# A third expert tile gathered by 0/1 products, and idle matmuls ahead of two products, in a vision tower with routed experts

### What does this kernel compute?

```python
logits = x @ gate_w + gate_b
probs = softmax(logits)
topv, topi = top_k(probs, K)                  # K = 2 of E = 8 experts
topv = topv / sum(topv)
comb = sum(topv[..., None] * one_hot(topi, E), axis=2)
h = gelu(einsum('bnd,edf->bnef', x, w1) + b1) # D = 192, F = 768
y = einsum('bnef,efd->bned', h, w2) + b2
ffn_out = einsum('bne,bned->bnd', comb, y)
spec_out = clip(feats) @ out_w + out_b        # feats: a recurrence along the tokens
out = layernorm(x + ffn_out + bk_scale * spec_out)
```

### What was edited?

NEAR becomes 3. The 0/1 matrices stay in two buffers, so the third is written over the first once the first product has read it. Its writing stands in VectorE's program before the combine weights; its weights' copy stays in the later loop. One idle matmul goes ahead of the wait for the rank product's input, and three ahead of the first `pick_rows`; there the wait for the second-layer weights (`d_w2`) is moved too. Their results are not used. The input table `route` grows by 128 columns.

```diff
-NEAR = 2
+NEAR = 3
...
-        oh = arena[:, S * XW:S * XW + NEAR * NT * P].rearrange("p (i t s) -> p i t s", i=NEAR, t=NT)
+        oh = arena[:, S * XW:S * XW + 2 * NT * P].rearrange("p (i t s) -> p i t s", i=2, t=NT)
...
             for i in range(1, NEAR):
+                if i >= 2:
+                    dve.wait_ge(xg_mm, i - 1)
                 for t in range(NT):
-                    own(nc.vector.tensor_scalar(oh[:, i, t, :], column[i], slot_f[:, 1, t:t + 1], None, ALU.is_equal))
+                    own(nc.vector.tensor_scalar(oh[:, i % 2, t, :], column[i], slot_f[:, 1, t:t + 1], None, ALU.is_equal))
                 dve.wait_ge(v_done, n)
                 for t in range(NT):
-                    nc.vector.scalar_tensor_tensor(out=oh[:, i, t, :], in0=column[i], scalar=slot_f[:, 0, t:t + 1],
-                                                   in1=oh[:, i, t, :], op0=ALU.is_equal,
+                    nc.vector.scalar_tensor_tensor(out=oh[:, i % 2, t, :], in0=column[i], scalar=slot_f[:, 0, t:t + 1],
+                                                   in1=oh[:, i % 2, t, :], op0=ALU.is_equal,
                                                    op1=ALU.add).then_inc(near_rdy, 1)
-                stage_w1(i)
+                if i < 2:
+                    stage_w1(i)
...
+            mm(ps[:, 0, 0:XW], id_s[:], zero[:], start=True, stop=True)
             pe.wait_ge(tri_rdy, 1)
             pe.wait_ge(pick_rdy, 1)
...
             last.then_inc(rank_mm, 1)
+            pe.wait_ge(d_w2, 16 * E)
+            for k in range(3):
+                mm(ps[:, 0, 0:F // 2], id_s[:], w2_s[:, k, 0:2, :], start=True, stop=True)
...
-                        last = mm(xg_ps[:, c * P:(c + 1) * P], ht[:, t, c * P:(c + 1) * P], oh[:, i, t, :],
+                        last = mm(xg_ps[:, c * P:(c + 1) * P], ht[:, t, c * P:(c + 1) * P], oh[:, i % 2, t, :],
...
-            pe.wait_ge(d_w2, 16 * E)
-
```

### What does the profiler show before the change?

The page is one execution under the profiler, slowest core; times in us unless marked ns, Lnnn a source line. Parts: engine busy times, 40 slices in busy tenths (PEclk is TensorE's granted clock), DMA queues, the critical chain, the costliest instruction groups (busy, mean ns, idle before and its releaser), DMA issues.

```text
span 188.0 us, 3187 instructions
## 1 busy us (share of the span) xinstructions
PE 167.7 (89%) x1072; PEld 145.8 (78%) x1072; DVE 94.3 (50%) x277; ACT 61.8 (33%) x147; POOL 102.2 (54%) x219
## 2 busy tenths in 40 slices
PE   7999998899996799237999899999999999999970
PEld 5777775468764487137989699999999999999960
DVE  1007989899878882685962022442222222201045
ACT  0354637675444473850021142211111112221000
POOL 1499975851004204106885778887788787322212
PEclk9999999999999999965899999999999999999998
DMA  6997049999999940001222920000000122010333
GB/s 187 326 389 304 0 152 283 247 255 249 248 252 263 367 150 5 0 2 56 84 84 72 287 77 3 0 0 5 0 0 24 65 81 69 21 42 26 89 126 97
DMA packets 13634, 23.44 MB, mean 125 GB/s; under 512 B 1787, under 2 KB 10000, under 8 KB 13490
## 3 DMA queue, kind: packets, MB, share of 16 engines
q1 hardware_dynamic: 10862, 18.68, 34.1%
q0 software_dynamic: 1248, 2.76, 4.1%
q10 hardware_dynamic: 1508, 1.80, 2.9%
HBM read 17.92 MB, written 5.31 MB: 124 GB/s over the span
## 4 chain that ended last, share of the span: by engine, by line
PE 69%; DVE 11%; POOL 7%; DMA 6%; issue 4%; ACT 2%; DVEq 0%; ACTq 0%; POOLq 0%
PE ps L1177 20%; PE ps L1190 15%; PE ps L1051 7%; DVE conv L746 6%; PE ps L986 6%; POOL slot_rows L483 5%; PE ps L1112 2%; PE ps L974 2%; PE ps L965 2%; DMA diag_s<-slot_results 2%; PE ps L994 2%; PE ps L1113 2%; DMA slot_rows<-sent,slots 1%; PE ps L995 1%; DMA slot_results<-arena,home 1%
## 5 line engine op out<-in xcount | busy, mean ns | idle before, releaser
L1177 PE MATMUL ps<-conv 128*128 128x128 f32 x384 | 45.8, 276 | 1.4 <-ACT conv L663 1.4
L1177 PEld LDWEIGHTS ps<-conv 128*128 128x128 f32 x384 | 44.7, 192 | 2.1 <-ACT conv L663 2.1
L746 DVE SCALAR_TENSOR_TENSOR conv<-conv,vecs 128x240 f32<-128x240 f32 (+1 forms) x94 | 36.8, 450 | 7.8 <-ACT conv L553 7.3
L1190 PE MATMUL ps<-w_s,conv 128*128 x192 | 33.5, 326 | 0.0
L932 DVE COPY arena<-ps 128x192 f32<-128x192 f32 x16 | 5.7, 358 | 50.5 <-PE ps L1190 50.5
L1190 PEld LDWEIGHTS ps<-w_s,conv 128*128 128x128 f32 x192 | 30.9, 190 | 0.0
L663 ACT COPY conv<-ps 128x256 f32<-128x256 f32 x16 | 6.0, 373 | 64.1 <-PE ps L1168 50.8
L491 POOL DMA_INDIRECT slot_results<-arena,home x16 | 17.6, 1102 | 14.5 <-DVE arena L932 11.2
L986 PE MATMUL ps<-arena 128*128 128x288 f32 x72 | 17.7, 407 | 0.0
L483 POOL DMA_INDIRECT slot_rows<-sent,slots x10 | 11.8, 1184 | 10.3 <-DVE slots L856 7.6
L986 PEld LDWEIGHTS ps<-arena 128*128 128x128 f32 x72 | 13.6, 190 | 4.0 <-issue 0.3
(11 more groups left out here) (230 smaller groups left out, 252.1 us busy)
## 6 DMA issues: line engine op xcount, KB each, us to landing
w_s<-in_w SPq DMA_DIRECT2D x8, 576.0 KB, 17.0
w_s<-in_w SPq DMA_DIRECT2D x8, 384.0 KB
slot_rows<-zero SPq DMA_DIRECT2D x1, 2048.0 KB, 23.3
arena<-in_x SPq DMA_DIRECT2D x4, 432.0 KB, 9.7
w_s<-in_w SPq DMA_DIRECT2D x8, 192.0 KB
pw_s<-in_pw SPq DMA_DIRECT2D x1, 1152.0 KB, 11.7
arena<-slot_rows SPq DMA_DIRECT2D x1, 1024.0 KB, 7.0
route_s<-in_route SPq DMA_DIRECT2D x1, 579.5 KB, 11.5
```

Source lines behind the costliest of these rows:

```text
L746: ins = nc.vector.scalar_tensor_tensor(out=o, in0=a, scalar=w, in1=o, op0=ALU.mult, op1=ALU.add)
L1177: last = mm(p1_ps[i % 2][:, c * P:(c + 1) * P], w1_cur[:, i % 2, k * F + c * P:k * F + (c + 1) * P], xs[:, i % 2, k * P:(k + 1) * P], star ...
L1190: last = mm(y_ps[i % 2], hT[:, i % 2, k * P:(k + 1) * P], w2_flat[:, bass.ds(expert * (FK * D) + k * D, D)], start=(k == 0), stop=(k == FK ...
```

### What were the times without the change?

| what | value |
|---|---|
| median time | 190.3 us |
| the profiled execution's own time | 189.87 us |
| its span | 188.0 us |
| TensorE busy | 167.7 us (89%) |
| VectorE busy | 94.3 us (50%) |
| GpSimd busy | 102.2 us (54%) |
| mean granted TensorE clock | 0.969 |
| first row load issued (SPq L325) | 101.67 us |
| idle ahead of the first load's transpose (L1167) | 0.37 us |
| the two transposes of a later tile (L1167, L1168) on the chain | 0.11 us each |

### What was predicted before the run?

The prediction took TensorE's path to the end as the bound: -1.5 us earlier start, +2.85 third product, -0.2 transposes, +0.6 wait make +1.7 us, rounded down to about +1.5 us. It forecast 191.8 us, range 190.3 to 192.9 us.

### Did it help?

The kernel now needs 1.1% more time.

The kernel before takes 189.63 us (median of 10 runs beside these), the changed one 191.65 us: ratio 1.0107, 95% interval 1.0083 to 1.013. It is 2.0 us slower. The profiled executions took 189.87 and 191.71 us, with spans of 188.0 and 189.9 us.

What follows compares the result with a forecast made beforehand.

Steps and rivals of the forecast that it cites:

- 191.8 us: Whole kernel: the forecast time, slower than before; chance of slower by over 0.5% was 0.66.
- The first 0/1 product doubles its speed behind the idle matmuls: First 0/1 product on TensorE: idle matmuls lift the half clock, 4.61 us against 2.40 us; gain smaller than 2.2 us.
- The expert products start 1.5 us sooner, held by VectorE's copy of the first tile's weights: First expert product: starts near 89.8 us instead of 91.3 us, limited by the weight copy; gain 1.5 us.
- The first second-layer product waits 0.6 us for the combine weights, which VectorE copies after writing the third tile's 0/1 matrices: First second-layer product: ready at 98.1 us, waits for combine weights moved to 98.7 us; cost 0.6 us.
- The third tile's 0/1 product costs 2.85 us, less 0.2 us for the two transposes that it replaces: Third tile on TensorE: product with its copy wait adds 2.85 us; the replaced transposes were hidden apart from 0.2 us.
- The wait for the gathered rows was almost nil before, so there is nothing to win there: Gathered rows: the wait was already almost nil, so the earlier work hides nothing there.
- The sum: Whole kernel: -1.5 + 2.85 - 0.2 + 0.6 = +1.7 us, rounded down to about +1.5 us, all on TensorE's path.
- TensorE works almost without a break from the rank product on: TensorE from rank product to last product: almost no break, so the start of the expert products matters.

### Why was the prediction right, and where it was off?

The prediction said 191.8 us, slower than the kernel before; 191.65 us against 189.63 us were measured, ratio 1.0107. The main cause is the third expert tile's 0/1 product. It holds TensorE for 2.86 us with the wait for its copy (101.35 to 104.21 us), in a stretch where TensorE was the limit already, and replaces two transposes worth 0.22 us, whose rows were loaded while TensorE had other work. Two runs show it: with the third tile and without any idle matmul the kernel takes 191.67 us, the whole slowdown; and the changed kernel with that one product cut from 20 to 4 instructions, all else kept, takes 189.62 us, as before the change.

- **The first 0/1 product doubles its speed behind the idle matmuls.** It did: 4.61 us became 2.40 us. In the traces of three other kernels with the same idle matmuls it took 2.47, 2.60 and 3.37 us, and without them 4.61 us in both traces, so the size of this gain varies. The granted clock was 0.50 from 80 to 86 us and 1.00 from 86.5 us on, where it had stayed at 0.50 up to 91 us. The idle matmuls themselves delayed the product a little: they ran at the lower clock for 4.09 us, and it began at 86.55 us, 0.41 us after its matrices were there (85.04 + 1.10 = 86.14 us), where it had been 0.15 us before the change.
- **The expert products start 1.5 us sooner, held by VectorE's copy of the first tile's weights.** The limit was the right one (0.86 us of idle time that this copy ended), the size was too large. Counted from the start of VectorE's slot arithmetic it was 1.26 us. The forecast took off 0.16 us for a faster rank product, and that product did not get faster: its last part takes 1.21 us in both traces, with the granted clock at 0.50 in both. The rest is 0.15 us between the copy's end (90.20 us) and the product's start (90.35 us).
- **The first second-layer product waits 0.6 us for the combine weights, which VectorE copies after writing the third tile's 0/1 matrices.** It lost 0.56 us, of which 0.40 us show as idle time. With that copy moved ahead of the writing the wait vanished and the kernel took 190.94 us, 0.7 us less than the changed kernel.
- **The third tile's 0/1 product costs 2.85 us, less 0.2 us for the two transposes that it replaces.** Measured 2.86 us, with the transposes at 0.11 us each.
- **The wait for the gathered rows was almost nil before, so there is nothing to win there.** Nearly so. Ahead of the third tile's transpose the weight load had stood idle for 0.37 us, and the second-layer product before it took 4.14 us from start to start, where 3.90 us is its length without such a wait: 0.24 us. The change removed this, and the forecast put it at nothing. With two tiles and the idle matmuls TensorE stood idle for 0.89 us for the loaded rows (its weight load for 1.18 us), and the kernel took 189.27 us, 0.35 us less than before it (interval of the ratio 0.9953 to 0.9996). A third tile by products does take the load off the chain, but it pays 2.86 us to be rid of a wait of 0.24 us, or of 0.89 us with the faster start.
- **The sum.** With the measured sizes it is -1.26 + 0.56 + 2.86 - 0.22 = +1.94 us. From the start of the slot arithmetic to the last copy of results the traces show 92.78 us against 90.86 us, +1.92 us. That the two agree so closely is partly chance, as the sum leaves out the 0.24 us of the removed wait. The forecast's own terms, -1.5 + 2.85 - 0.2 + 0.6, gave +1.75 us, and it then rounded them down to +1.5 us with no row to rest on. That step was the wrong one: the time moved by 2.0 us.
- **191.8 us.** That this lies only 0.15 us from the measured time is luck. It was counted from 190.3 us, the median of the first three runs of the kernel before, where ten runs gave 189.63 us: a base 0.67 us too high and a change 0.52 us too small nearly cancel.
- **TensorE works almost without a break from the rank product on.** It does not: before the change it stood idle for 3.53 us between that product and the first 0/1 product, until VectorE had written the matrices. The sum does not use this sentence, and the expert products behind do run nearly without a break.

Two smaller differences between the profiled executions cancel: the slot arithmetic began 0.32 us later, and the last load of results on the chain took 3.20 us, not 3.57 us.

What the idle matmuls give within the changed kernel is not settled: the traces with and without them differ by 0.63 us at the last copy of results, the times (191.65 and 191.67 us) by nothing. The trace without them is that of the slowest of its six executions (192.05 us), which also had the lowest mean granted clock of the six, 0.964; the other five had 0.970 to 0.973. In the kernel before, too, the executions with a lower clock took longer: the median of the ten at 0.960 to 0.963 is 189.95 us, of the thirteen at 0.966 to 0.971 189.46 us. So part of the 0.63 us may be the clock of that one execution; this was argued from the runs and not tested. Nor were the one idle matmul ahead of the rank product and the three behind it run apart. The part of the gain that the changed kernel did not keep is seen in its trace: 1.26 us at the first expert product, 0.63 us at the first second-layer product, with the wait for the combine weights between them.

### What carries over to other kernels?

Before a product on TensorE replaces a load, compare its time with the idle time that the load caused: here 2.86 us of a full engine bought off a wait of 0.24 us. Speeding up one stage pays up to the next wait only, so walk the chain forward and ask what comes due next (here the weight copy, the combine weights and, with two tiles, the row loads). New work on a second engine also moves whatever stands behind it in that engine's program: put what another engine waits for first (worth 0.56 us here).

### What did the runs show of the hardware?

- **An idle matmul ahead of the rank product did not keep the clock up.** Windows of the trace of the kernel before, then of the changed kernel (the stretch, its length, busy time of PE, PEld, DVE, ACT and POOL with counts, the granted clock, the share and rate of the DMA):

```profile
79.50:80.00 0.50, 0.00 (x0) 0.00 (x0) 0.47 (x6) 0.50 (x3) 0.00 (x0) 1.00 0.00 0
80.00:80.50 0.50, 0.00 (x0) 0.00 (x0) 0.47 (x2) 0.50 (x2) 0.00 (x0) 1.00 0.00 0
80.50:81.00 0.50, 0.16 (x1) 0.19 (x2) 0.40 (x3) 0.25 (x2) 0.00 (x0) 0.88 0.00 0
```

```profile
79.50:80.00 0.50, 0.50 (x2) 0.17 (x2) 0.50 (x7) 0.50 (x3) 0.00 (x0) 0.65 0.00 0
80.00:80.50 0.50, 0.36 (x1) 0.00 (x0) 0.47 (x4) 0.50 (x2) 0.00 (x0) 0.50 0.00 0
```

The clock fell to its lower level (1.2 GHz) while the idle matmul ran, about 1 us earlier than in the kernel before, where TensorE was doing nothing at that time. That it fell earlier cannot be put down to the idle matmul. With the third tile and no idle matmul at all it was already down at 78.5 us:

```profile
78.50:79.00 0.50, 0.50 (x5) 0.50 (x6) 0.50 (x8) 0.50 (x3) 0.00 (x0) 0.50 0.00 0
```

In all six traces TensorE stood idle for about 2.7 us up to a product that starts at 78.4 to 78.9 us. The fall came at different times, between 77.5 and 81 us, and in three of the traces already within that stop.

- **The rise does not come at a fixed point of the program.** With the same idle matmuls it came at about 86.5 us in the changed kernel (a mean clock of 0.52 from 86 to 86.5 us, 1.00 behind that) and at about 88.5 us with two tiles (0.54 from 88 to 88.5 us), where the first 0/1 product took 3.37 us, not 2.40. The page "TensorE: Matmul & The Clock Gate" of the Trainium skill says in the section "What's actually happening" that the activity window is "free-running" and does not restart with the kernel. These two traces agree, as far as two can. It made little difference here: from the start of the slot arithmetic the first expert product came after 7.55 us in the changed kernel, where it waited for VectorE's weight copy, and after 7.63 us with two tiles, where ScalarE's copy of the tile's rows came last.
- **A wait costs more than its idle time.** The 0.40 us of idle time shown ahead of the second-layer product put it off by 0.56 us. Without a stop the trace has the next product begin 0.16 us before the modelled end of the one before it (95.67 + 2.94 = 98.61 us against 98.45 us), and this overlap is lost as well.
